# First attention layer of a four-layer kernel: the layer norm's last step is moved from VectorE to ScalarE, with one more buffer for its input

## The edit

ScalarE gets a new step R, which makes the normalised rows as a copy with a scale and a bias per row: `xn0 = y0 * root + (-mean * root)`. VectorE's step N keeps its place and makes the bias alone, 128x1, into column 1 of `mv0`. `y0` gets two buffers, by tile, and Y waits until ScalarE has read the buffer two tiles before. PE's N and POOL's G now wait for ScalarE's R, which itself takes over the waits for PE's N and POOL's G of two tiles before. R-2 stands on ScalarE between O0 and C1, R-1 between C2 and E3.

```diff
-        y0 = sb("y0", [P, D], where=l0)
+        y0 = [sb(f"y0_{t}", [P, D], where=l0) for t in range(2)]
...
-        sb("beside_l0", [P, 96], where=l1)
+        sb("beside_l0", [P, 352], where=l1)
...
             def normed_turned0(i, c):
-                wait(D0t["normed"], i, c)
+                wait(A0["normalised"], i, c)
...
+            def normed0(i, c):
+                wait(D0t["normed"], i, c)
+                wait(E0["normed_turned"], i, c - 2)
+                wait(G0s["scaled"], i, c - 2)
+                copy(xn0[c][:, :], y0[c][:, :], mv0[c][:, 1:2], mv0[c][:, 3:4]).then_inc(A0["normalised"].sem, 1)
+
...
-            for step, i, k in steps0("Q1 O0 C1 N-2 H-1 O1 E2 C2 E3 O2 N-1 C3 H0 E4 O3 E5 C4"):
+            for step, i, k in steps0("Q1 O0 R-2 C1 N-2 H-1 O1 E2 C2 R-1 E3 O2 N-1 C3 H0 E4 O3 E5 C4"):
...
             def sums0(i, c):
                 wait(E0["projected"], i, c)
                 wait(G0s["bias"], i, c)
-                own(D0t["sums"], i, c, v.tensor_tensor(y0[:, :], ps[:, 7, 0:D], xb0[c][:, :], ALU.add))
-                own(D0t["stats"], i, c, v.bn_stats(st0[:, :], y0[:, :]))
+                wait(A0["normalised"], i, c - 2)
+                own(D0t["sums"], i, c, v.tensor_tensor(y0[c][:, :], ps[:, 7, 0:D], xb0[c][:, :], ALU.add))
+                own(D0t["stats"], i, c, v.bn_stats(st0[:, :], y0[c][:, :]))
...
             def normed0(i, c):
                 wait(G0s["root"], i, c)
-                wait(E0["normed_turned"], i, c - 2)
-                wait(G0s["scaled"], i, c - 2)
-                v.scalar_tensor_tensor(xn0[c][:, :], y0[:, :], mv0[c][:, 0:1], mv0[c][:, 3:4].broadcast_to([P, D]), ALU.subtract, ALU.mult
-                                       ).then_inc(D0t["normed"].sem, 1)
+                v.tensor_scalar(mv0[c][:, 1:2], mv0[c][:, 0:1], mv0[c][:, 3:4], -1.0, ALU.mult, ALU.mult
+                                ).then_inc(D0t["normed"].sem, 1)
...
             def rows0(i, c):
-                wait(D0t["normed"], i, c)
+                wait(A0["normalised"], i, c)
```

More of the change, by code:

```diff
@@ L340, in build @@
         E0 = tallies("l0_pe", own_pe, q=1, scores=4, turned_a=4, turned_b=4, values=4, heads=4, heads_turned=2, projected=2, normed_turned=2)
-        A0 = tallies("l0_act", own_act, q_high=1, heads_out=4, weights=4, high=4, heads_turned=2, normed_turned=2)
+        A0 = tallies("l0_act", own_act, q_high=1, heads_out=4, weights=4, high=4, heads_turned=2, normed_turned=2, normalised=2)
         D0t = tallies("l0_dve", own_dve, q_low=1, masked=4, maxima=4, inverse=2, heads=2, sums=2, stats=2,
@@ L1271, in _ @@
                     normed_columns0(i, k)
+                elif step == "R":
+                    normed0(i, k)
                 elif step == "H":
```

## The computation

```
q = x @ Wq + bq ; k = ctx @ Wk + bk ; v = ctx @ Wv + bv      # 32 query heads of 8, 8 key heads
attn = softmax(q k^T / sqrt(8) + mask)
x1   = (attn v) @ Wo + bo + x                                # the row sum, "y0" in the kernel
x    = (x1 - mean(x1)) * rsqrt(var(x1) + 1e-6) * gamma + beta
```

## Where the time went without the edit

| | |
|---|---|
| median of 3 runs | 1196.94 us (1193.95 to 1203.74) |
| the profiled execution | 1195.42 us |
| its span, first to last instruction | 1193.4 us |
| outside the span | 2.0 us |
| busy in the span: PE, VectorE, ScalarE, POOL | 90%, 61%, 49%, 39% |
| mean granted TensorE clock, share of 2.4 GHz | 0.963 |
| first layer in the span | about 7 to 213 us |

### Profiler output for the unedited kernel

How to read it: one execution, slowest core, us unless ns; L and a number is a source line. 1 busy time by engine, 2 the same in 40 slices (tenths; PEclk the granted TensorE clock), 3 DMA queues, 4 the chain that set the end, 5 groups by cost and what they waited for, 6 DMA issues and landing times.

```text
span 1193.4 us, 18480 instructions
## 1 busy us (share of the span) xinstructions
PE 1070.4 (90%) x6532; PEld 774.2 (65%) x6532; DVE 722.7 (61%) x1462; ACT 588.7 (49%) x1085; POOL 469.0 (39%) x464
## 2 busy tenths in 40 slices
PE   5988986799999969999799989999799999997998
PEld 3766765356665546777477756667677666666777
DVE  5788773567677553344466666664555676675553
ACT  1666654166665644555266732322576423335543
POOL 3768575434331023110155524342455243434231
PEclk9999799799999989999699999999899999999999
DMA  8100006777764110100022200000222100000001
GB/s 289 26 1 2 1 3 99 117 103 107 104 109 62 73 36 1 62 1 1 5 85 89 89 27 1 1 1 1 70 75 87 71 1 1 1 1 1 18 19 35
DMA packets 37152, 55.95 MB, mean 47 GB/s; under 512 B 12550, under 2 KB 29510, under 8 KB 34758
## 3 DMA queue, kind: packets, MB, share of 16 engines
q1 hardware_dynamic: 34854, 53.99, 20.4%
q10 hardware_dynamic: 2208, 0.79, 0.3%
HBM read 45.34 MB, written 9.18 MB: 46 GB/s over the span
## 4 chain that ended last, share of the span: by engine, by line
PE 53%; DVE 17%; issue 9%; POOL 9%; ACT 9%; DMA 2%; SPq 1%; ACTq 0%; POOLq 0%; DVEq 0%
PE ps L1136 9%; PE ps L1115 6%; PE ps L998 5%; PE ps L928 5%; PE ps L823 4%; POOL p L1993 3%; PE ps L727 3%; PE ps L790 3%; DVE v L1814 3%; PE ps L999 2%; PE ps L804 2%; DVE vh_low L1784 2%; ACT g L1183 2%; ACT pT L1183 2%; ACT kh_high L1183 2%
## 5 line engine op out<-in xcount | busy, mean ns | idle before, releaser
L1183 ACT ACTIVATE pT<-ps 128x512 f32<-128x512 f32 (+1 forms) x144 | 74.4, 559 | 170.0 <-PE ps L1127 124.8
L1650 DVE TENSOR_REDUCE nm<-ps 128x1 f32<-128x320 f32 x256 | 114.4, 486 | 53.4 <-PE ps L790 50.7
L1136 PE MATMUL ps<-v,pT 128*128 128x256 f32 x512 | 122.8, 393 | 11.0 <-ACT pT L1183 4.8
L2161 POOL TENSOR_TENSOR pn<-p,sm 128x1024 f32<-128x1024 f32 x32 | 60.8, 1901 | 156.5 <-DVE sm L1886 156.5
L1136 PEld LDWEIGHTS ps<-v,pT 128*128 128x128 f32 x512 | 96.6, 194 | 30.8 <-ACT pT L1183 14.7
L1115 PE MATMUL ps<-g,hT 128*128 128x512 f32 x256 | 115.2, 593 | 1.2 <-DVE p L1878 1.2
L1186 ACT ACTIVATE p<-p 128x1024 f32<-128x1024 f32 (+1 forms) x64 | 68.2, 1066 | 63.2 <-DVE p L1878 54.5
L998 PE MATMUL ps<-wb,hid_high 128*128 128x512 f32 x256 | 96.5, 415 | 0.0
L2141 POOL TENSOR_TENSOR wl<-bun_m,wh 128x512 fp32r<-128x512 f32 x64 | 78.2, 1221 | 43.0 <-ACT wh L1183 43.0
L1186 ACT ACTIVATE pT<-ps 128x512 f32<-128x512 f32 x160 | 85.3, 606 | 15.5 <-PE ps L804 15.3
L790 PE MATMUL ps<-ks,qs 97*128 97x320 bf16 x256 | 71.2, 310 | 15.0 <-DVE nm L1650 7.9
(11 more groups left out here) (224 smaller groups left out, 2640.4 us busy)
## 6 DMA issues: line engine op xcount, KB each, us to landing
bun_m<-in_heads SPq DMA_DIRECT2D x32, 515.0 KB, 3.5
ks<-k_parts SPq DMA_DIRECT2D x48, 160.0 KB
qs<-q_parts SPq DMA_DIRECT2D x48, 128.0 KB
q_parts<-qp SPq DMA_DIRECT2D x8, 384.0 KB, 9.2
k_parts<-kp SPq DMA_DIRECT2D x8, 384.0 KB, 7.4
w<-in_w SPq DMA_DIRECT2D x2, 1024.0 KB, 7.1
xr<-in_x SPq DMA_DIRECT2D x1, 2048.0 KB, 20.3
out<-xr SPq DMA_DIRECT2D x16, 128.0 KB, 1.7
```

The costliest lines, as they stand in the source:

```text
L1136: last = mm(o, pT3[half][:, n, :], v3[:, bass.ds(i, 1), 4 * half + n, :], start=half == 0 and n == 0, stop=half == 1 and n == 3)
L1183: return nc.scalar.activation(o, x, ACT.Identity, bias=bias, scale=scale)
L1650: v.tensor_reduce(nm1[i % 2][:, t, h:h + 1], ps[:, u % 2, 0:KEYS1], X, ALU.max, negate=True).then_inc(D1t["maxima"].sem, 1)
L2161: g.tensor_tensor(pn3[t][:, :, :], p3[t][:, :, 0:SC], sm3[t][:, :].unsqueeze(2).broadcast_to([P, H3, SC]), ALU.mult).then_inc(G3["weights" ...
```

## On the chip

The edit saved 1.0% of the run time.

The changed kernel takes 1184.25 us (median of 13 runs, 1182.65 to 1192.15), the kernel before 1196.94 us (13 runs, 1192.68 to 1203.85): a ratio of 0.990 with a 95% interval of 0.9873 to 0.9927. The forecast was 1184. So this profile tells what a turn looks like now, and its end has to be read apart from the median.

The account below looks back on a forecast made before the run. PE, busy 90%, was taken as the bound, with VectorE little slacker in the fastest turn. Gains of 10.2 us in five turns and 2.3 us in the sixth make 12.5 us, taking 1196.9 us to 1184; range 1178 to 1194.

Parts of the forecast that it names:

- Offset and copy: The added instructions: a 128x1 two-operation form on VectorE, 0.15 us, and a 128x256 copy on ScalarE, 0.60 us.
- N-1: Where PE waits for tile 1's rows: its 1.85 us stand becomes about 0.6 plus 0.65 us, gaining 0.73 us a turn.
- N-2, the waits, the buffer: Place where the removed form is mostly short, the new waits, and the second y0 buffer: all counted as nothing in five turns.
- The clock: Four of five turns lose 6.54 us in sum to 1.2 GHz; with milder stands the clock was taken to stay.
- rival 1: The clock falls all the same in the turns; only 5.0 us are gained, 1192 us; chance 0.29.
- The five turns: The first layer's five whole turns, 100.28 us together: 5 x 0.73 + 6.54 = 10.2 us gained.
- the sixth: The turn from 159.00 us: 0.73 at N-1, 1.0 for its clock, 0.6 for earlier PE values; together 2.3 us.
- From the layer to the end: Behind the layer: loads, the last 11.93 us long, start when the rows are done, so the gain is carried on.
- rival 4: Behind the layer, long loads or the next layer's clock take the gain back: 1196 us, no change; chance 0.07.
- Rival 2: POOL holds the one-column offset too at N-1: 1.4 us later in each of six turns, 1205 us; chance 0.06.
- Rival 3: VectorE bounds the turns: each of five gains 2 us, 6.4 us more in all, 1178 us; chance 0.10.
- the first reading: At N-1, VectorE's 2.12 us are a wait for POOL's long subtraction, through the shared port pair.

Follow-up runs that it names:

- run 5: The kernel before, with twelve unused identity transposes filling PE's wait for the rows at N-1; 1190.93 us, ratio 0.9944.
- Run 8: The changed kernel, with ScalarE making each tile's copy twice, the first into a tile that nothing reads; 1192.76 us, ratio 0.9953.
- run 9: The kernel before, with only the second y0 buffer and the 1 KB shift of the next layer's tiles; 1196.77 us, ratio 0.9992.
- run 6: The changed kernel, with four unused identity transposes on PE ahead of N-1 and four behind it; 1183.98 us, ratio 0.9895.
- runs 1 and 2: The kernel before, VectorE's form written with one SBUF tensor and two scalars per row: whole (1194.94 us), or cut into 1 and 255 columns (1199.38 us).
- run 3: The kernel before, with one more wait: POOL's subtraction starts when VectorE has made the rows of N-1; 1179.13 us, ratio 0.986.
- run 2: The kernel before, VectorE's form written with one SBUF tensor and cut into 1 and 255 columns; 1199.38 us, ratio 1.0012.

## Afterwards

### Why the prediction was right, and where not

The time (1184 said, 1184.25 measured) and most of the steps held:

- *Offset and copy.* 0.205 us where 0.15 was taken, 0.601 us where 0.60 was. The offset has two operations with operands out of the tile, L1614 one; the row it was read from was the nearest and 0.05 us too low.
- *N-1.* PE's stands are 0.63 and 0.51 us (0.6 and 0.65 said), the second released by the exponential, as walked. A turn at full clock takes 17.95 us, 0.88 less than the 18.83 that run 5 shows for the old stand; 0.73 was said. Run 8 shows that this chain is the path. From the mark to H0 it takes 118.72 - 114.54 = 4.18 us, where run 5 takes 4.83, so N-1 gives 0.65; the other 0.23 come behind H0, where the prediction counted nothing.
- *N-2, the waits, the buffer.* Nothing is to be seen of a loss (run 9 for the buffer), and the 0.23 us behind H0 are a small gain that was not in the sum.
- *The clock.* What the lower clock cost before was sized rightly: 6.54 us said, 6.50 us in the turns of run 5. That it would stay in every turn was wrong. This is the step that failed: "milder than the one with 1.44 us that kept its clock". In both profiles of the changed kernel one of five turns falls, and costs 20.93 - 17.95 = 2.98 us. Two stands of 1.14 us together don't always keep the clock; run 6, which fills them, has no such turn. So of rival 1's condition, turns that do and turns that don't, a fifth came true. Nor can a length be named that loses it: in these profiles it fell behind every stand of 1.85 or 1.86 us (ten, in the kernel before and run 9), behind three of ten of 1.75 to 1.78 (runs 1 and 2), and behind none of three of 1.32 or 1.44. What decides between like turns stays open.
- *The five turns* thus give 8.0 us in place of 10.2 (5 x 0.88 + 6.54 - 2.98 = 7.96), the sixth 2.4 (2.3 said). The last turn, costed at nothing, lost 2.6 us (23.15 against 20.57 us in the kernel before), with its clock at 0.82 where it was 1.00; the first mark stands 0.6 us earlier. The sum is the 8.4 us by which the layer ends earlier.
- *From the layer to the end.* "The gain is carried on" holds within the spread of the rest in the table. In the profiled execution 4.8 us are given back there, beside a clock of 0.53 where it was 0.80: rival 4 in part, by the clock and not by the loads. The path itself is another than the one walked: from 203.91 to 230.45 us the second layer's work on PE, at 1.2 GHz, and on VectorE stands on it, and PE no longer waits for the loads. No profile shows the execution at the median, 7.5 us shorter than the profiled one; its mean clock of 0.971 against 0.955 fits less time at 1.2 GHz, but where it saves that stays open. The prediction's 12.5 us and the median's 12.7 therefore agree more closely than their terms do: that much is luck.

*Rival 2* didn't come: the offset is never held. The rule that it leaned on, in the Trainium skill, VectorE: DVE Perf Modes, perf-mode tier table, read with SBUF — State Buffer, section on the two separate sides, does describe the form with one tensor: 256 and 255 columns are held up to 2.2 us (runs 1 and 2). For one column the runs show no hold (205 and 269 ns with POOL at work). *Rival 3*, VectorE as the bound, fell: VectorE is busy 2.4 us less a turn, and a turn gets 0.88 shorter at full clock. And the first reading, that the 2.12 us are a wait for POOL, is shown by run 3, where the same instruction takes 0.48 us when POOL's starts behind it.

### What to carry to other kernels

If a VectorE instruction from SBUF to SBUF takes several times its shortest use and ends with a long POOL instruction that began just before it, try first whether it waits for POOL, as it did here: let POOL wait for it, for 0.66 us there bought more (1179 us) than moving the work to another engine (1184). Work moved to another engine stands ahead of what that engine did next, and only the part of the gain that passes this queue arrives: walk to the step that PE waits for last. A stand of PE is worth more than its length where the clock falls behind it, here 6.5 us in five turns, beside 0.88 us a turn for the shorter stand; whether a stand keeps the clock has to be measured turn by turn. And a clock kept in one place can be lost in another (run 2), so look at the clock over the whole span before calling it a gain.

### What the runs showed of the hardware that was not expected

- A VectorE form of one SBUF tensor with two scalars per row is held by POOL at 255 columns (mean 1226 ns) as at 256, and at 1 column it is not (269 ns).
- Idle time of PE that is filled with transposes that nothing reads paid 6.5 us in the median of the kernel before (run 5), with the rows as late as ever.
- Like stands of PE can keep the clock or lose it: behind 1.75 to 1.78 us it stayed in seven turns and fell in three (runs 1 and 2).
- What lies behind the layer takes 980 to 986 us, and goes with the granted clock in its first 40 us, 0.87 down to 0.63, in ten of eleven profiles.
- Executions of one kernel differ by nearly as much as the change gained: the kernel before by 11.8 us (1193.00 to 1204.83, 23 executions beside runs 8 and 9), the changed one by 9.7. They go with their mean granted clock: of the changed kernel's first 13, the three over 1191 us have 0.955 to 0.960, those under 1184 us 0.971 to 0.974.
